# Ranked rows scattered by rank, or picked by token number

## The diff under test

The ranks are turned into token numbers. VectorE subtracts 256 from the ranks and compares them with the places 0 to 255 (`spots`, 512 tokens by 256 places); a new TensorE unit, IX, multiplies that with the token numbers in one-column matmuls, which gives for each place the token that has it (`picks`). The normed rows are stored once as they are (`store_rows`), and two indirect gathers for each router read the 256 selected rows (`pick`). On the way out two indirect scatters write the heavy rows to their tokens in a table that holds zeros (`spread`), one plain load reads the whole table, and two transfers from zero rows in DRAM clear it again (`zero_out`). Many units and stages of VectorE and GpSimd have other slots. The diff, cut to its core:

```diff
 SLOT_UNITS = {
-    0: [("K", 1), ("V", 3)],
-    1: [("HO", 0), ("HT", 0)],
-    2: [("HO", 1), ("Q", 2)],
-    3: [("HT", 1), ("K", 2)],
+    0: [("K", 1), ("HT", 0)],
+    1: [("V", 3), ("HO", 1), ("HT", 1)],
+    2: [("HO", 0), ("K", 2)],
...
     12: [("FD", 1), ("SR", 0), ("FC", 2), ("YA", 0), ("YA", 1)],
-    13: [("FD", 2), ("FC", 3), ("RK", 0)],
-    14: [("SR", 1), ("FD", 3), ("FC", 4), ("YA", 2), ("YA", 3)],
-    15: [("FD", 4), ("HK", 1), ("FC", 5), ("ZT", 0)],
-    16: [("YA", 4), ("FD", 5), ("HQ", 1), ("FC", 6)],
-    17: [("FD", 6), ("YA", 5), ("ZT", 1), ("FC", 7)],
-    18: [("RK", 1), ("YA", 6), ("NK", 0), ("FD", 7)],
-    19: [("NV", 0), ("YA", 7)],
-    20: [("LO", 0), ("NV", 2)],
-    21: [("LO", 1), ("NQ", 0)],
-    22: [("NV", 1)],
-    23: [("LO", 2), ("NQ", 1)],
+    13: [("FD", 2), ("HK", 1), ("FC", 3), ("RK", 0)],
+    14: [("SR", 1), ("FD", 3), ("YA", 2), ("FC", 4), ("IX", 0), ("YA", 3)],
+    15: [("FD", 4), ("ZT", 0), ("FC", 5)],
+    16: [("FD", 5), ("YA", 4), ("HQ", 1), ("FC", 6)],
+    17: [("FD", 6), ("ZT", 1), ("FC", 7), ("YA", 5)],
+    18: [("YA", 6), ("RK", 1), ("NV", 2), ("FD", 7)],
+    19: [("NQ", 0), ("YA", 7), ("IX", 1)],
+    20: [("NK", 0), ("LO", 0)],
+    21: [("LO", 1)],
+    22: [("NV", 1), ("LO", 2)],
+    23: [("NV", 0), ("NQ", 1)],
 }
 
 
 LAST_ORDER = [*range(LIGHT // 2), *range(LIGHT, SLOTS)] + [p * T + m for m in range(T) for p in (2, 3)]
 LAST_UNITS = {
     0: [("K", 1), ("HT", 0), ("HT", 1)],
-    1: [("V", 3), ("HO", 0), ("HO", 1), ("LO", 3)],
-    3: [("HK", 0)],
-    4: [("HQ", 0), ("HV", 1)],
-    6: [("HQ", 1)],
...
-POOL_SLOTS = {"rstd1": 3, "gather": 3, "rstd3": 7, "rstd2": 11, "norm_rows": 13, "scatter0": 17, "scatter1": 18}
-LAST_POOL_SLOTS = {"gather": 1, "rstd3": 6, "tail_gather": 20}
+POOL_SLOTS = {"rstd1": 3, "gather": 3, "rstd3": 8, "rstd2": 14, "norm_rows": 14, "pick0": 18, "pick1": 20}
+LAST_POOL_SLOTS = {"gather": 2, "rstd3": 7, "tail_gather": 19}
...
-    "start": [("ZT", 0), ("ZT", 1), ("SR", 0), ("NQ", 0), ("NK", 0), ("RK", 0), ("NV", 0), ("SR", 1), ("NV", 1),
-              ("NQ", 1), ("NV", 2), ("RK", 1)],
+    "start": [("ZT", 0), ("ZT", 1), ("SR", 0), ("NQ", 0), ("NK", 0), ("RK", 0), ("NV", 0), ("SR", 1), ("IX", 0),
+              ("NV", 1), ("NQ", 1), ("NV", 2), ("RK", 1), ("IX", 1)],
...
-        sorted_rows = [nc.dram_tensor(f"sorted_rows{r}", [N, D], F32, kind="Internal").ap() for r in range(2)]
+        normed_rows = nc.dram_tensor("normed_rows", [N, D], F32, kind="Internal").ap()
+        zero_rows = nc.dram_tensor("zero_rows", [SEL, D], F32, kind="Internal").ap()
         routed_out = nc.dram_tensor("routed_out", [N, D], F32, kind="Internal").ap()
...
-        rank = sb("rank", [P, 2, T], I32)
-        rank_kept = sb("rank_kept", [P, T], I32)
+        places = sb("places", [P, SEL], BF16)
+        tokens = sb("tokens", [P, 2, T], BF16)
+        rank = sb("rank", [P, 2, T])
+        picks = sb("picks", [P, 2, 2, SEL // P], I32)
...
+        spots = late[:, 512:1024].bitcast(BF16).rearrange("p (t n) -> p t n", t=T)
...
-            sp.dma_start(routed_out[0:SEL, :].rearrange("(p r) d -> p (r d)", p=P),
-                         probsT[:, :]).then_inc(zero_rows_stored, 16)
+            sp.dma_start(zero_rows.rearrange("(p r) d -> p (r d)", p=P), probsT[:, :]).then_inc(zero_rows_stored, 16)
+            for i in range(N // SEL):
+                sp.dma_start(routed_out[i * SEL:(i + 1) * SEL, :].rearrange("(p r) d -> p (r d)", p=P),
+                             probsT[:, :]).then_inc(out_zeroed, 16)
...
-            def load_sorted(segment, n):
-                sp.wait_ge(scattered, 128 * n + 128)
+            def store_rows(n):
+                sp.wait_ge(hn_ready, n + 1)
+                if n > 0:
+                    sp.wait_ge(picked[0], 32 * n)
+                    sp.wait_ge(picked[1], 32 * n)
+                    seal_waits(sp)
+                sp.dma_start(normed_rows.rearrange("(t p) d -> p t d", p=P), hn[:, :, :]).then_inc(rows_stored, 16)
+
+            def load_spread(n, in_tail=False):
+                sp.wait_ge(ho_spread, 32 * n + 32)
+                if in_tail:
+                    wait_drained(sp, "last", n, ("Z3", 0), ("Z3", 1))
+                    seal_waits(sp)
+                    for half, there in enumerate((spread_loaded, tail_loaded)):
+                        ts = half_tiles(half)
+                        sp.dma_start(gathered[:, ts.start:ts.stop, :], routed_out[half * SEL:(half + 1) * SEL, :].rearrange(
+                            "(t p) d -> p t d", p=P)).then_inc(there, 16)
+                    return
+                if n < B - 2:
+                    sp.wait_ge(rows_stored, 16 * n + 32)
                 seal_waits(sp)
-                if segment != "start":
-                    wait_drained(sp, segment, n - 1, ("HT", 1))
-                for r in range(2):
-                    sp.dma_start(routed[:, r, :, :], sorted_rows[r][N - SEL:N, :].rearrange(
-                        "(t p) d -> p t d", p=P)).then_inc(sorted_loaded, 16)
+                sp.dma_start(gathered[:, :, :], routed_out.rearrange("(t p) d -> p t d", p=P)).then_inc(spread_loaded, 16)
+
+            def zero_out(n):
+                sp.wait_ge(spread_loaded, 16 * n + 16)
+                for i in range(N // SEL):
+                    sp.dma_start(routed_out[i * SEL:(i + 1) * SEL, :], zero_rows).then_inc(out_zeroed, 16)
 
             def store(n, half):
                 sp.wait_ge(final_ready, 2 * n + half + 2)
                 sp.dma_start(batch(out, n)[:, 2 * half:2 * half + 2, :],
                              spikes[:, half, :].rearrange("p (t d) -> p t d", t=2)).then_inc(out_stored, 16)
-
-            def store_ho(segment, b, kind="HO"):
-                for t in range(2):
-                    wait_drained(sp, segment, b, (kind, t))
-                    seal_waits(sp)
-                sp.dma_start(routed_out[N - SEL:N, :].rearrange("(t p) d -> p t d", p=P),
-                             ho).then_inc(ho_stored, 16)
 
             def iteration(segment, b, first=False, last=False):
                 if not last:
...
-                    store_ho(segment, b)
+                    load_spread(b - 1)
...
+                if not first:
+                    zero_out(b - 1)
                 if not last:
-                    load_sorted(segment, b + 1)
+                    store_rows(b + 1)
                 if last:
-                    store_ho(segment, b, "HX")
+                    load_spread(b, in_tail=True)
...
+            pool.iota(places[:, :], pattern=[[1, SEL]], base=0, channel_multiplier=0,
+                      allow_small_or_imprecise_dtypes=True).then_inc(tokens_made, 1)
+            pool.iota(tokens[:, 0, :], pattern=[[0, T]], base=0, channel_multiplier=1,
+                      allow_small_or_imprecise_dtypes=True).then_inc(tokens_made, 1)
+            pool.iota(tokens[:, 1, :], pattern=[[P, T]], base=0, channel_multiplier=0,
+                      allow_small_or_imprecise_dtypes=True).then_inc(tokens_made, 1)
...
+                if n > 0:
+                    pool.wait_ge(rows_stored, 16 * n)
...
-            def scatter(segment, n, r, t):
-
-                if t == 0:
-                    wait_drained(pool, segment, n - 1, ("RK", r))
-                    pool.wait_ge(hn_ready, n + 1)
-                    if not (isinstance(n, int) and n == 0):
-                        pool.wait_ge(sorted_loaded, 32 * n)
-                    seal_waits(pool)
-                pool.indirect_dma_start(out=sorted_rows[r], out_offset=bass.IndirectOffsetOnAxis(
-                    ap=rank[:, r, t:t + 1], axis=0), in_=hn[:, t, :], in_offset=None).then_inc(scattered, 16)
-
-            def save_rank(n):
-                if not (isinstance(n, int) and n == 0):
-                    pool.wait_ge(rows_gathered, 64 * n)
-                pool.wait_ge(scattered, 128 * n + 128)
+            def pick(segment, n, r):
+
+                wait_drained(pool, segment, n - 1, ("IX", r))
+                pool.wait_ge(rows_stored, 16 * n + 16)
+                if segment != "start":
+                    wait_drained(pool, segment, n - 1, ("HT", r))
                 seal_waits(pool)
-                pool.tensor_copy(rank_kept[:, :], rank[:, 0, :]).then_inc(rank_saved, 1)
-
-            def gather(n, last, in_tail=False):
-
-                pool.wait_ge(rank_saved, n + 1)
-                pool.wait_ge(ho_stored, 16 * n + 16)
-                if not last:
-                    pool.wait_ge(scattered, 128 * n + 256)
-                if in_tail:
-                    wait_drained(pool, "last", n, ("Z3", 0), ("Z3", 1))
+                for q in range(SEL // P):
+                    pool.indirect_dma_start(out=routed[:, r, q, :], out_offset=None, in_=normed_rows,
+                                            in_offset=bass.IndirectOffsetOnAxis(ap=picks[:, n % 2, r, q:q + 1], axis=0)
+                                            ).then_inc(picked[r], 16)
+
```

(132 more changed lines are left out.)

## The computation

```python
def route(rt, num):
    scores = jnp.einsum('bnd,d->bn', x, rt)
    idx = jnp.argsort(scores, axis=-1)
    ...
    return (sel_s, sel_i)          # the last num of idx, weights that come to 1
sq, iq = route(rt_q, NQ)           # NQ = NKV = 256 of 512
skv, ikv = route(rt_kv, NKV)
rq = jnp.take_along_axis(x, iq[:, :, None], 1)
rkv = jnp.take_along_axis(x, ikv[:, :, None], 1)
...                                # rms norm, projections, full attention of rq on rkv
ho = ho * sq[:, :, None]
heavy_out = jnp.zeros_like(x).at[jnp.arange(b)[:, None], iq].set(ho)
return light_out + heavy_out
```

## Baseline

| | before |
|---|---|
| median of 3 runs | 929.52 us (929.01 to 931.14) |
| profiled execution | 928.83 us, span 926.6 us |
| PE (TensorE matmul) busy | 826.6 us, 89% |
| PEld (weight loads, beside PE) | 629.1 us, 68% |
| ScalarE busy | 614.3 us, 66% |
| VectorE busy | 571.7 us, 62% |
| GpSimd busy | 259.9 us, 28% |
| mean granted TensorE clock | 0.966 of full speed |
| moved by DMA | 45.32 MB, mean 49 GB/s |
| chain that ended last | PE 66%, VectorE 13%, ScalarE 9%, no known cause 5%, unknown queue 5% |

### Its profile

One profiled execution on the slowest core, in us unless ns is written; L12 is line 12 of the kernel. 1 busy time (PEld: TensorE's weight loads), 2 busy tenths in 40 slices (PEclk: granted clock), 3 DMA queues, 4 the chain that ended last, 5 costly groups with the idle time before them and its releaser, 6 DMA issues.

```text
span 926.6 us, 23364 instructions
## 1 busy us (share of the span) xinstructions
PE 826.6 (89%) x8914; PEld 629.1 (68%) x8914; DVE 571.7 (62%) x1658; ACT 614.3 (66%) x1738; POOL 259.9 (28%) x324
## 2 busy tenths in 40 slices
PE   5769689999989999999989999899989999899775
PEld 2446466678766877678766876678767876677574
DVE  6655743785558656775658646784668645533644
ACT  1158565788568866787568866787668865688332
POOL 3420232321342133322342033323332043100533
PEclk9979789999999999999999999999999999999888
DMA  9220002200231003200130012200130012100200
GB/s 314 74 80 30 24 30 81 64 2 2 70 98 30 1 30 104 64 2 13 58 103 25 1 41 93 64 2 24 47 104 24 2 41 79 44 1 2 61 3 23
DMA packets 32478, 45.32 MB, mean 49 GB/s; under 512 B 3929, under 2 KB 26721, under 8 KB 32369
## 3 DMA queue, kind: packets, MB, share of 16 engines
q1 hardware_dynamic: 26944, 31.24, 10.5%
q0 software_dynamic: 4608, 12.59, 4.1%
q10 hardware_dynamic: 816, 0.00, 0.0%
HBM read 28.85 MB, written 14.97 MB: 47 GB/s over the span
## 4 chain that ended last, share of the span: by engine, by line
PE 66%; DVE 13%; ACT 9%; issue 5%; another core or an unknown queue 5%; DMA 1%; POOL 1%; SPq 0%; DVEq 0%; ACTq 0%; POOLq 0%
PE ps_unit L986 26%; PE ps_y L1099 8%; PE ps_turned L1150 6%; PE ps_unit L1036 6%; PE ps_scores L1124 4%; PE ps_turned L1170 4%; PE ps_turned L1185 3%; PE ps_unit L1041 3%; ACT probs L920 2%; PE ps_scores L1133 2%; DVE row_min L1413 1%; ACT probs L930 1%; DVE hn L1388 1%; DMA late<-in_L_wmod 1%
## 5 line engine op out<-in xcount | busy, mean ns | idle before, releaser
L920 ACT ACTIVATE probs<-ps_scores,row_min 128x192 f32<-128x192 f32 (+2 forms) x384 | 161.2, 425 | 107.3 <-DVE row_min L1413 63.3
L930 ACT ACTIVATE probs<-probs,row_inv 128x192 f32<-128x192 f32 (+2 forms) x384 | 155.4, 456 | 0.0
L1413 DVE TENSOR_REDUCE row_min<-ps_scores 128x2 f32<-128x512 f32 (+1 forms) x128 | 78.8, 616 | 106.0 <-remote 45.3
L1150 PEld LDWEIGHTS ps_turned<-ident,probs 64*128 64x128 f32 x1280 | 56.6, 140 | 99.1 <-issue 93.8
L1150 PE MATMUL ps_turned<-ident,probs 64*128 64x64 f32 x1280 | 81.7, 238 | 40.7 <-DVE loT L1430 28.7
L986 PE MATMUL ps_unit<-xT,wqkv 128*128 128x512 f32 x384 | 111.9, 429 | 4.4 <-POOL xT L736 4.4
L1099 PE MATMUL ps_y<-wprojT,hid_parts 128*128 128x256 f32 x768 | 103.8, 286 | 0.2
L1099 PEld LDWEIGHTS ps_y<-wprojT,hid_parts 128*128 128x128 f32 x768 | 97.4, 190 | 8.4 <-issue 4.0
L986 PE MATMUL ps_unit<-h_parts,wfcT 128*128 128x512 f32 x336 | 90.2, 403 | 0.6 <-DVE h_parts L1349 0.6
L986 PEld LDWEIGHTS ps_unit<-xT,wqkv 128*128 128x128 f32 x384 | 72.7, 198 | 25.8 <-issue 11.6
L938 ACT ACTIVATE probsT<-ps_turned 128x384 f32<-128x384 f32 x128 | 61.9, 484 | 34.8 <-PE ps_turned L1175 25.4
(11 more groups left out here) (169 smaller groups left out, 1647.7 us busy)
## 6 DMA issues: line engine op xcount, KB each, us to landing
xa<-in_L_attn_x SPq DMA_DIRECT2D x8, 512.0 KB, 4.2
routed<-sorted_rows SPq DMA_DIRECT2D x16, 256.0 KB, 3.0
lx<-in_L_attn_x SPq DMA_DIRECT2D x8, 512.0 KB, 3.9
out_x<-spikes SPq DMA_DIRECT2D x16, 256.0 KB, 2.2
routed_out<-late SPq DMA_DIRECT2D x8, 256.0 KB, 2.1
full<-mod_rows SPq DMA_DIRECT2D x7, 256.0 KB, 4.3
sorted_rows<-hn,rank POOLq DMA_INDIRECT x64
gate_a<-mod_rows SPq DMA_DIRECT2D x8, 128.0 KB
```

What stands on the lines that cost most here:

```text
L920: ins = act.activation(probs[:, probs_buffer(n), probs_columns(s, part)], ps_scores[:, part, lo:hi], ACT.Exp, bias=row_min[:, n % 3, part: ...
L930: ins = act.activation(rows, rows, ACT.Identity, scale=row_inv[:, n % 3, part:part + 1])
L1150: ins = pe.transpose(ps_pT[:, c, i * W:(i + 1) * W], probs[rows, probs_buffer(n), run * P:(run + 1) * P], ident[rows, rows])
L1413: ins = dve.tensor_reduce(row_min[:, n % 3, :], ps_scores[:, :, lo:hi], AX.X, ALU.min)
```

## Expected

TensorE was taken to set the pace (97.37 of 103.00 us busy a steady batch); -15 + 13 + 1 - 1 = -2 us, from 929.5 to 927.5 us, range 915 to 938.

## Measured

The kernel now needs 2.2% less time.

The changed kernel takes 907.95 us (median of 8 runs, 906.23 to 913.29) against 929.58 us before (8 runs, 928.69 to 931.14): a ratio of 0.9777, 95% interval 0.9753 to 0.9801, or 21.6 us less. The profiled execution took 906.2 us, its span is 904.2 us.

A forecast was written before the change was run, and what follows sets the result against it.

The forecast's parts named there:

- this mechanism and its sign: Under the scatters and gathers, GpSimd's back-to-back indirect transfers hold VectorE back; issuing six, two at a time, saves time.
- its two main terms: Whole kernel: -15 us from losses under indirect transfers taken as gone, +13 us from one-column matmuls added on PE.
- fewer transfers: Steady batch: six indirect transfers, two at a time, end PE's losses under scatters and gathers, 2 us a batch.
- two new TensorE units and what comes with them: On PE: two groups of 16 one-column matmuls add 1.8 us a batch, 13 us over seven.
- both losses: PE's idle time under the scatters (1.03 us) and the four gathers (put at 1.0), both taken as gone.
- the 2 us of the last batch: Last batch: 2 us more saved there, beside 13 us over six batches, as the losses under indirect transfers go.
- The start of 0.39 us: On PE: each new group of matmuls pays 0.39 us to start besides 0.53 us of matmuls.
- Setup +1, tail -1: Setup: two zeroing transfers and later first heavy rows, about +1 us; tail: two fewer indirect transfers, about -1 us.
- The other side: Rank, compare, matmul and copy keep one of two unit banks; PE stands 1.3 us more a batch, about 937 us.
- The eight compares: On VectorE: eight compares of 256 columns, half of 0.69 us each, 2.8 us a batch, mostly in idle time.

## Afterwards

### Why the prediction was wrong, and what it had right

The main cause of the measured gain is that half of GpSimd's indirect transfers are gone. While GpSimd issues them in a row, TensorE's completion signals are seen late, and the engines that wait for TensorE stand. The old kernel with half of the transfers, and nothing else of the change, took 0.9731 of its time (907.5 against 932.2 us); the changed kernel takes 0.9777 (907.95 against 929.58 us). The whole change with all units in their old places took 0.9794. Putting 28 indirect scatters back into the changed kernel brought it to 0.9922, while 28 plain stores of the same size from SyncE left it at 0.9766. With all transfers as before, the new places alone gave 0.9917.

The forecast had this mechanism and its sign. What failed are the sizes of its two main terms and a term that it left out. Per steady batch, with the length of a batch taken between fixed points of TensorE's work:

| | forecast | measured | from |
|---|---|---|---|
| fewer transfers | -2.0 us | -2.5 us | old kernel with half of them: 103.15 to 100.66 |
| two new TensorE units and what comes with them | +1.8 us | +0.7 us | whole change in the old places against that: 101.36 |
| new places of the units | nothing | -0.8 us | changed kernel against that: 100.60 |
| together | -0.2 us | -2.55 us | 103.15 to 100.60 |

Step by step:

- *Faster, because bursts of indirect transfers on GpSimd hold VectorE, and the change thins them out.* The direction and the agent were right. What was held was not VectorE itself: TensorE's completion signals were seen up to 3.2 us late, and VectorE and ScalarE both waited for them.
- *Taking both losses away is worth 2 us a batch and 2 us in the last one, 15 us in all.* Too small. It was read from the idle time just before TensorE's next transposes (1.03 us for the scatters, and 1.0 assumed for the gathers); and 2 us in six batches are 12 us, not the 13 that were added up. The old kernel with half of the transfers shows 2.5 us a batch: 1.23 us in the slot of the gathers, 1.13 and 0.2 in two slots of the scatters. Its measured time is 24.7 us less. In the profiled executions it is 20.4 us less, 12.3 of them in five steady batches and 8.1 at the two ends, where the forecast had only the 2 us of the last batch and 1 us of the tail: 2.4 us up to the third batch, 2.7 in the last batch's slots (94.5 for 97.2), 3.0 behind them (51.0 for 54.0). The ends are less sure than the steady part, since TensorE's clock is lower and changes there (0.83 of full speed in the mean behind the last batch before the change): three kernels with the same end took 48.3, 50.0 and 52.1 us for it.
- *The two new units cost TensorE 1.8 us a batch, 13 us in all.* Over twice too much, and in a steady batch the largest miss (1.1 us of 2.35). With the units against without them, in the old places and with equally few transfers, a batch takes 101.36 against 100.66 us: 0.7 us; the slot of the first unit grew by 0.48 us and that of the second by 0.38. One group of 16 matmuls lasts 0.55 us, as forecast (0.53). The start of 0.39 us that was added for each is idle time of the weight loads and lies under other matmuls (the matmuls ahead of the rank unit end at 332.39 us, its first weights load at 332.32), so it should not have been added. In measured time the units and all that comes with them are the step from 0.9731 to 0.9794, some 6 us of 930, give or take 3.
- *The places do nothing.* The forecast gave them no term. With the new way of picking rows they give 0.76 us a batch (101.36 to 100.60), and slots 0 to 3 account for it: TensorE's wait of 1.1 us for VectorE before the first output unit of the heavy branch is gone. In measured times the two ratios, 0.9794 and 0.9777, lie within each other's intervals. With the old way the places alone give 2.0 us a batch, because they also take away part of what the late signals cost, and lose much of it in the last batch.
- *Setup +1, tail -1.* Setup fits: the first transposes of the first batch start 0.7 us later. The tail became 5.7 us shorter in the profiled execution. 3.0 us of that are there with half of the transfers alone; since kernels with the same end differ by almost 4 us there, the rest is not assigned.
- *The other side, a chain of rank, compare, matmul and copy that keeps a bank.* It did not come about: the two slots grew by no more than the matmuls themselves. The eight compares took about 0.22 us each (0.87 us for four), not 0.35.

In sum the forecast was -15 + 13 = -2 us, 927.5 us with a range down to 915. Measured in the same terms (ratios times 930 us) it is about -25 + 6 - 2 = -21. The three measured parts are those of one order of steps. In the other order the places come first and take 2.0 us of the 2.55 of a batch, as both act on the same two slots; but in the measured time they come to 0.8% that way, and the fewer transfers and the units together to the other 1.4%.

What stays open is how the issue of an indirect transfer holds the signals of another engine. The runs show that it goes with indirect transfers issued by GpSimd and not with bytes; whether plain transfers issued by GpSimd do the same was not tried.

### What to carry to other kernels

An indirect transfer is not free because GpSimd has time. In this kernel rows of four and five of them held most of TensorE's signals, the last of them until about 1 us after the last issue, and with them every engine that waited for TensorE. Use as few as the data needs (gather the selected rows instead of scattering all of them), and end each row where TensorE still has other work. And price such a stall by the distance between two fixed points of the pacing engine with and without it, not by the idle time that one record shows.

### What the hardware showed that was not expected

- While GpSimd issues indirect transfers back to back (0.96 us each, 0.3 us apart), semaphore signals of TensorE are seen up to 3.18 us after the modelled end of the matmul (the median of all is 0.02 us), and TensorE works on meanwhile. After rows of four and five the last of them come 1.1 us after the end of the last issue: 340.20 after 339.13 before the change, 342.21 after 341.11 with the extra scatters, 335.44 after 334.38 with half of the transfers. After the pairs of the changed kernel it is 0.4 to 0.5 us.
- In the steady part of all eight kernels, every signal of TensorE that was over 0.3 us late was pending during such an issue or up to 1.2 us after it. Outside these times the highest is 0.21 us, with or without plain transfers in flight.
- In these kernels on a single core, idle time whose releaser the profile calls "remote" always ended during such an issue or within 1.5 us after it. There is none of it in the changed kernel, where no signal of TensorE is over 1.5 us late.
- What a row costs depends on where it ends. One indirect transfer alone in a slot changed the slot's length by 0.02 us at most; two in a slot with a single unit cost 0.96 us; the fifth in a row of five scatters cost 1.13 us where a row of four had cost nothing; four gathers in a slot with one light unit cost 1.23 us more than two.
